# Fused attention: norms and rotations of a group in three parts, the route's steps placed earlier in a group, the next batch's statistics over four steps

**Profile.** How to read it: one execution, slowest core, us unless ns; L and a number is a source line. 1 busy time by engine, 2 the same in 40 slices (tenths; PEclk the granted TensorE clock), 3 DMA queues, 4 the chain that set the end, 5 groups by cost and what they waited for, 6 DMA issues and landing times. The chain is left out here.

```text
span 3644.6 us, 69790 instructions
## 1 busy us (share of the span) xinstructions
PE 3148.6 (86%) x20960; PEld 2715.1 (74%) x20960; DVE 2461.8 (68%) x5686; ACT 1721.7 (47%) x4049; POOL 1498.9 (41%) x2449
## 2 busy tenths in 40 slices
PE   3499999898989988998898899989876685999997
PEld 1388888787878878888787788888765454888876
DVE  2366766767777787777777677777766224777775
ACT  2255655555555544555555455555531112555554
POOL 0132332234444343335444343444421604777775
PEclk7699999999999999999999999999996676999999
DMA  8401100120100011101011120101012115999997
GB/s 276 160 31 38 40 26 26 61 82 33 47 32 35 32 55 63 65 32 44 34 35 55 35 77 32 46 32 46 17 59 93 57 70 153 237 246 239 247 239 159
DMA packets 184983, 308.74 MB, mean 85 GB/s; under 512 B 27040, under 2 KB 104736, under 8 KB 175504
## 3 DMA queue, kind: packets, MB, share of 16 engines
q1 hardware_dynamic: 132976, 220.89, 17.7%
q0 software_dynamic: 37120, 67.33, 9.8%
q10 hardware_dynamic: 14752, 18.88, 1.5%
HBM read 227.28 MB, written 79.83 MB: 84 GB/s over the span
## 5 line engine op out<-in xcount | busy, mean ns | idle before, releaser
L660 POOL TENSOR_TENSOR attnT<-scaled,attnT 128x256 fp32r<-128x256 f32 x256 | 186.9, 736 | 918.4 <-ACT attnT L746 917.8
L932 DVE TENSOR_TENSOR pT<-bank,pT 128x512 fp32r<-128x512 f32 (+3 forms) x768 | 400.6, 549 | 88.2 <-ACT pT L759 87.6
L759 ACT ACTIVATE pT<-bank 128x512 fp32r<-128x512 f32 (+3 forms) x768 | 353.5, 501 | 148.6 <-PE bank L1235 145.5
L733 ACT ACTIVATE probs<-psS,nmax 128x128 f32<-128x128 f32 (+7 forms) x512 | 388.4, 759 | 51.6 <-DVE nmax L914 51.6
L914 DVE TENSOR_REDUCE nmax<-psS 128x1 f32<-128x128 f32 (+7 forms) x512 | 383.0, 748 | 5.3 <-PE psS L1220 2.7
L1235 PE MATMUL bank<-ident,probs 128*128 128x128 f32 x2304 | 348.9, 279 | 42.1 <-DVE pT L932 41.5
L98 PE MATMUL bank<-pT,lat 128*128 128x256 f32 (+1 forms) x1280 | 369.7, 289 | 0.0
L99 PE MATMUL bank<-pT,lat 128*128 128x256 f32 (+1 forms) x1280 | 362.2, 283 | 0.0
L100 PE MATMUL bank<-pT,lat 128*128 128x256 f32 (+1 forms) x1280 | 360.4, 282 | 0.0
L714 ACT ACTIVATE sq<-bank 128x512 f32<-128x512 f32 x256 | 153.1, 598 | 407.1 <-PE bank L100 404.8
L98 PE MATMUL bank<-wqk,xnT 128*128 128x256 f32 x1024 | 303.6, 297 | 21.3 <-DVE kT L908 15.6
(11 more groups left out here) (350 smaller groups left out, 9568.8 us busy)
## 6 DMA issues: line engine op xcount, KB each, us to landing
wqk<-wqk_split SPq DMA_DIRECT2D x32, 1280.0 KB, 5.5
wvo<-wvo_split SPq DMA_DIRECT2D x32, 1024.0 KB, 4.8
gu_raw<-in_w_gate SPq DMA_DIRECT2D x64, 352.0 KB, 4.8
gu_raw<-in_w_up SPq DMA_DIRECT2D x64, 352.0 KB, 6.1
dn_raw<-in_w_down SPq DMA_DIRECT2D x64, 256.0 KB, 3.8
wqk_split<-part ACTq DMA_DIRECT2D x10, 1024.0 KB, 7.7
wvo_split<-vo ACTq DMA_DIRECT2D x16, 512.0 KB, 7.7
acc<-in_x SPq DMA_DIRECT2D x16, 512.0 KB, 5.0
```

Source lines behind the costliest of these rows:

```text
L660: nc.gpsimd.tensor_tensor(attnT[:, 1, h, at], scaled[u % 2][:], attnT[:, 0, h, at].bitcast(F32), ALU.subtract).then_inc(S["attn_low"], 1)
L733: nc.scalar.activation(probs[n % 4][:, 0:(t + 1) * P], psS[:, n % 2, 0:(t + 1) * P], ACT.Exp, bias=nmax[:, n % 4:n % 4 + 1], scale=1.0, ac ...
L759: nc.scalar.activation(pT[u % 2][:, 0, 4 * c:4 * c + k, (n % 2) * P:(n % 2 + 1) * P], psT[c][:, 0:k * P].rearrange("p (j q) -> p j q", q=P ...
L932: nc.vector.tensor_tensor(pT[u % 2][:, 1][at], psT[c][:, 0:k * P].rearrange("p (j q) -> p j q", q=P), pT[u % 2][:, 0][at].bitcast(F32), AL ...
```

**Old kernel.**

| what | before |
|---|---|
| median of 3 runs | 3652.3 us |
| the profiled execution's own time | 3646.28 us |
| its span | 3644.6 us |
| TensorE matmul busy | 3148.6 us (86%) |
| TensorE weight load busy | 2715.1 us (74%) |
| VectorE busy | 2461.8 us (68%), 5686 instructions |
| ScalarE busy | 1721.7 us (47%) |
| GpSimd busy | 1498.9 us (41%), 2449 instructions |

**Task.**

```python
x = x + attn(layernorm(x), ...)      # x: (4, 1024, 512)
x = x + ffn(layernorm(x), ...)

# attn
q = rmsnorm((x @ wq).reshape(b, s, 16, 128), q_norm_w)
latent = x @ w_kv_down                                  # 128 wide
v = latent @ wv
q = concat(rope(q[..., :64]), q[..., 64:])
k = rmsnorm(concat(rope(latent @ w_k_rope), latent @ w_k_nope), k_norm_w)
out = softmax(causal(q @ k.T / sqrt(128))) @ v
return out @ wo

# ffn, the route: 8 of 64 experts for each token
scores = sigmoid(x @ router.T); sc = scores + e_bias
# the 4 best of 8 groups of experts, by the sum of their two best; in them the 8 best experts
# weights: scores of the chosen / their sum * 2.5; each expert takes its first 256 tokens
# output: weighted silu-gated experts + one shared MLP
```

**Patch.**

- The inverse norms, the rotations and the multiplication of a group's 8 tiles of q and k come in parts of 4, 2 and 2 tiles, at steps 9, 11 and 13 (10, 11 and 13 in the last group of a batch), in place of two halves of 4 at 9 (10) and 13. Each part's rotation still stands one step behind its norm.
- In groups that route but do not open a batch, the logits move from step 4 to 5, the choice from steps 8 to 10 to steps 7 to 9, the slot matmuls and slot rows from 11 to 10, the products from 12 to 11, the sums from 14 to 12, the entries from 15 to 13. In the group that opens a batch the logits move from 7 to 8, the choice from 8 to 9, the slots from 11 to 12, the products from 12 to 13; sums and entries stay at 14 and 15.
- The statistics of the next batch's rows come in two tiles a step over steps 0 to 3, in place of four in steps 0 and 1, and their seeds and Newton steps in two halves. The transposes of these rows start at step 4, in pairs, in place of step 3.
- Two waits of TensorE are left out where another wait on the same semaphore covers them.

The diff, cut to its core:

```diff
--- before.py
+++ after.py
@@ -405,7 +405,7 @@
     probs = [sb(st, f"probs{i}", [P, w * P]) for i, w in enumerate(WIDTH)]
     pT = [sb(st, f"pT{i}", [P, 2, 2 * (i + 1 + 2) , 2 * P], F32R) for i in range(2)]
     prod = sb(st, "prod", [P, 2, 4 * 2, PAIR, ROT])
-    newt = sb(st, "newt", [P, 3, 4 * 2 * PAIR])
+    newt = sb(st, "newt", [P, 3, TILES, 2 * PAIR])
     nmax = sb(st, "nmax", [P, 4])
     rsum = sb(st, "rsum", [P, 8])
     rinv = sb(st, "rinv", [P, 8])
@@ -468,6 +468,8 @@
     NCH = CHUNK[-1]
     PAIRS = TILES // 2
     CHAIN = 18
+    PARTS = [(0, 4), (4, 6), (6, 8)]
+    NP = len(PARTS)
 
     def project_at(kind, n):
         if kind.last:
@@ -490,7 +492,10 @@
         return n if n < TILES and not kind.first else None
 
     def x_turn_at(kind, n):
-        return {3: [0], 4: [1, 2], 5: [3, 4], 6: [5, 6], 7: [7]}.get(n, []) if kind.over else []
+        return {4: [0, 1], 5: [2, 3], 6: [4, 5], 7: [6, 7]}.get(n, []) if kind.over else []
+
+    def x_stats_at(kind, n):
+        return [2 * n, 2 * n + 1] if kind.over and n < 4 else []
 
     def x_norm_at(kind, n):
         return {3: [0, 1], 4: [2, 3], 5: [4, 5], 6: [6, 7]}.get(n, []) if kind.over else []
@@ -504,17 +509,18 @@
     def rms_at(kind, n):
         if kind.last:
             return None
-        return {10: 0, 13: 1}.get(n) if kind.over else {9: 0, 13: 1}.get(n)
-
-    def front(kind):
-
-        return 3 if kind.fresh else 0
-
-    RT_TURN, RT_LOGIT, RT_CHOOSE, RT_SLOT, RT_ROWS, RT_PRODS, RT_SUMS, RT_ENTRY = 3, 4, 8, 11, 11, 12, 14, 15
-    LEVELS = {(RT_CHOOSE, 0): (0, 1), (RT_CHOOSE, 1): (2, 3), (RT_CHOOSE, 2): (4,), (RT_CHOOSE, 3): (5,), (RT_CHOOSE, 4): (6,),
-              (RT_CHOOSE + 1, 0): (7,), (RT_CHOOSE + 1, 1): (8,), (RT_CHOOSE + 1, 2): (9,), (RT_CHOOSE + 1, 3): (10,),
-              (RT_CHOOSE + 1, 4): (11, 12), (RT_CHOOSE + 2, 0): (13,), (RT_CHOOSE + 2, 1): (14,), (RT_CHOOSE + 2, 2): (15, 16),
-              (RT_CHOOSE + 2, 3): (17,), (RT_CHOOSE + 2, 4): (18,)}
+        return {10: 0, 11: 1, 13: 2}.get(n) if kind.over else {9: 0, 11: 1, 13: 2}.get(n)
+
+    Plan = namedtuple("Plan", "front normed turn logit choose slot prods sums entry")
+
+    def plan(kind):
+
+        return Plan(3, 5, 6, 8, 9, 12, 13, 14, 15) if kind.fresh else Plan(0, 2, 3, 5, 7, 10, 11, 12, 13)
+
+    LEVELS = {(0, 0): (0, 1), (0, 1): (2, 3), (0, 2): (4,), (0, 3): (5,), (0, 4): (6,),
+              (1, 0): (7,), (1, 1): (8,), (1, 2): (9,), (1, 3): (10,),
+              (1, 4): (11, 12), (2, 0): (13,), (2, 1): (14,), (2, 2): (15, 16),
+              (2, 3): (17,), (2, 4): (18,)}
     SCATTER_AT = {3: [0], 4: [1], 5: [2], 6: [3], 7: [4], 8: [5], 9: [6], 10: [7]}
 
     def bank_table(kind):
...
@@ -612,13 +618,13 @@
 
     @block.gpsimd
     def _(pool):
-        def newton_qk(G, half):
-
-            v, minus_half, t = newt[:, 0], newt[:, 2], newt[:, 1]
-            y = rn[:, 4 * half:4 * half + 4].rearrange("p t s -> p (t s)")
-            c = [newton[:, i:i + 1].to_broadcast([P, 4 * 2 * PAIR]) for i in range(2)]
-            pool.wait_ge(S["seeded"], 2 * G + half + 1)
-            newton_steps(v, minus_half, t, y, c, S["newton_chain"], (2 * G + half) * 12, S["rn_made"])
+        def newton_qk(G, i):
+
+            at = slice(*PARTS[i])
+            v, t, minus_half, y = (x.rearrange("p t s -> p (t s)") for x in (newt[:, 0, at], newt[:, 1, at], newt[:, 2, at], rn[:, at]))
+            c = [newton[:, k:k + 1].to_broadcast([P, (at.stop - at.start) * 2 * PAIR]) for k in range(2)]
+            pool.wait_ge(S["seeded"], NP * G + i + 1)
+            newton_steps(v, minus_half, t, y, c, S["newton_chain"], (NP * G + i) * 12, S["rn_made"])
 
         def newton_steps(v, minus_half, t, y, c, chain, n, made):
 
...
@@ -633,11 +639,13 @@
                 hold(pool, chain, n + 4 * i + 4)
                 nc.gpsimd.tensor_tensor(y, y, t, ALU.mult).then_inc(chain if i + 1 < NEWTON else made, 1)
 
-        def newton_x(B):
-
-            c = [newton[:, i:i + 1].to_broadcast([P, TILES]) for i in range(2)]
-            pool.wait_ge(S["ln_seeded"], B + 1)
-            newton_steps(newt1[:, 0], newt1[:, 2], newt1[:, 1], rstd[:], c, S["ln_chain"], B * 12, S["ln_rstd"])
+        def newton_x(B, q):
+
+            at = slice(4 * q, 4 * q + 4)
+            c = [newton[:, i:i + 1].to_broadcast([P, 4]) for i in range(2)]
+            pool.wait_ge(S["ln_seeded"], 2 * B + q + 1)
+            newton_steps(newt1[:, 0, at], newt1[:, 2, at], newt1[:, 1, at], rstd[:, at], c, S["ln_chain"], (2 * B + q) * 12,
+                         S["ln_rstd"])
 
         def newton_row(R):
 
...
@@ -645,11 +653,11 @@
             pool.wait_ge(S["r_seeded"], R + 1)
             newton_steps(newt2[:, 0], newt2[:, 2], newt2[:, 1], rstd2[:], c, S["r_newton"], R * 12, S["r_rstd"])
 
-        def norm_qk(G, half):
-            newton_qk(G, half)
-            pool.wait_ge(S["rope_done"], 4 * G + 2 * half + 2)
-            pool.wait_ge(S["rn_made"], 2 * G + half + 1)
-            for t in range(4 * half, 4 * half + 4):
+        def norm_qk(G, i):
+            newton_qk(G, i)
+            pool.wait_ge(S["rope_done"], 2 * (NP * G + i) + 2)
+            pool.wait_ge(S["rn_made"], NP * G + i + 1)
+            for t in range(*PARTS[i]):
                 r = rn[:, t, :].unsqueeze(2).to_broadcast([P, 2 * PAIR, DK])
                 nc.gpsimd.tensor_tensor(qk[:, t], qk[:, t], r, ALU.mult).then_inc(S["qk_normed"], 1)
 
@@ -679,23 +687,24 @@
             for n in range(STEPS):
                 if n % 2 == 0 and not (kind.first and n < 4):
                     low_values(G, n // 2 - 2) if n >= 4 else low_values(G - 1, 2 * PAIRS - 2 + n // 2)
-                if kind.over and n == 2:
-                    newton_x(b + 1)
-                if kind.route and n == front(kind) + 1:
+                if kind.over and n in (2, 4):
+                    newton_x(b + 1, n // 2 - 1)
+                if kind.route and n == plan(kind).front + 1:
                     newton_row(R)
                 if kind.route and n == min(SCATTER_AT):
                     hold(pool, S["entries_made"], 3 * (R + 1))
                 if kind.route:
                     for j in SCATTER_AT.get(n, []):
                         scatter(j)
-                if kind.route and n == RT_PRODS:
+                if kind.route and n == plan(kind).prods:
                     products(R)
                 if rms_at(kind, n) is not None:
                     norm_qk(G + 1, rms_at(kind, n))
 
-        newton_x(0)
-        norm_qk(0, 0)
-        norm_qk(0, 1)
+        for q in range(2):
+            newton_x(0, q)
+        for i in range(NP):
+            norm_qk(0, i)
         batches(pool, body)
         G = BATCH * GROUPS - 1
         low_values(G, 2 * PAIRS - 2)
...
@@ -837,19 +846,20 @@
             hold(dve, S["ln_stats"], TILES * B + t + 1)
             nc.vector.bn_aggr(mv[:, t, :], stats[:, t, :]).then_inc(S["ln_mean"], 1)
 
-        def x_seeds(B):
-            hold(dve, S["ln_mean"], TILES * B + TILES)
-            nc.vector.tensor_scalar(newt1[:, 0], mv[:, :, 1], EPS_LN, None, ALU.add).then_inc(S["ln_var"], 1)
-            hold(dve, S["ln_var"], B + 1)
-            nc.vector.tensor_scalar(newt1[:, 1].bitcast(I32), newt1[:, 0].bitcast(I32), 1, None,
+        def x_seeds(B, q):
+            at = slice(4 * q, 4 * q + 4)
+            hold(dve, S["ln_mean"], TILES * B + 4 * q + 4)
+            nc.vector.tensor_scalar(newt1[:, 0, at], mv[:, at, 1], EPS_LN, None, ALU.add).then_inc(S["ln_var"], 1)
+            hold(dve, S["ln_var"], 2 * B + q + 1)
+            nc.vector.tensor_scalar(newt1[:, 1, at].bitcast(I32), newt1[:, 0, at].bitcast(I32), 1, None,
                                     ALU.logical_shift_right).then_inc(S["ln_halved"], 1)
-            hold(dve, S["ln_halved"], B + 1)
-            nc.vector.tensor_scalar(rstd[:].bitcast(I32), newt1[:, 1].bitcast(I32), -1.0, float(0x5F3759DF), ALU.mult,
+            hold(dve, S["ln_halved"], 2 * B + q + 1)
+            nc.vector.tensor_scalar(rstd[:, at].bitcast(I32), newt1[:, 1, at].bitcast(I32), -1.0, float(0x5F3759DF), ALU.mult,
                                     ALU.add).then_inc(S["ln_seeded"], 1)
 
...
@@ -870,32 +880,35 @@
             dve.wait_ge(S["squared"], TILES * G + t + 1)
             nc.vector.tensor_reduce(ss[:, t, :], sq[:], AX.X, ALU.add).then_inc(S["sq_summed"], 1)
 
-        def rotate(G, half):
-
-            dve.wait_ge(S["qk_copied"], TILES * G + 4 * half + 4)
-            x = qk[:, 4 * half:4 * half + 4].rearrange("p t (w s) n -> p (t w) s n", s=PAIR)
+        def rotate(G, i, opening=False):
+
+            at = slice(*PARTS[i])
+            n = 2 * (at.stop - at.start)
+            dve.wait_ge(S["qk_copied"], TILES * G + at.stop)
+            if not (opening and i == 0):
+                dve.wait_ge(S["rope_done"], 2 * (NP * G + i))
+            x = qk[:, at].rearrange("p t (w s) n -> p (t w) s n", s=PAIR)
             x1, x2 = x[:, :, :, 0:ROT], x[:, :, :, HALF:HALF + ROT]
```

(123 more changed lines are left out.)

**Estimate beforehand.** TensorE, busy 86% of the span, was taken to bound the attention stage. Terms 38 + 8 + 8 - 4 - 8 = 42 us won, taken as 37 us: predicted 3615 us, range 3578 to 3655.

**Outcome.** The kernel now needs 3.3% more time.

The kernel after takes 3771.8 us (median of 4 runs, 3763.9 to 3776.8) against 3650.1 us before in the same series: a ratio of 1.0328, 95% interval [1.0301, 1.0355]. It is 122 us slower; a gain of 37 us was forecast, and the slow end of the range was 3655 us.

The account below looks back on a forecast made before the run.

Parts of the forecast that it names:

- The step that failed: Six more rotation operations per group, half-size at 250 ns: VectorE 0.4 us more a group, about 13 us, counted as 4 us lost.
- a second Newton chain falls where GpSimd idles: Newton steps of the added part on GpSimd: claimed to fall in its idle time, with no cost in the sum.
- The products' place behind the norms: Route products behind four GpSimd norms, asked for a step earlier: about 0.7 us in 21 groups, 15 us, 8 us visible.
- The gain counted on the slot matmuls, 38 us: Slot matmuls moved from step 11 to 10 in 21 route groups: 38 of 50.4 us of TensorE waits won.
- The 8 us counted for the smaller parts: Normed rows of tiles 4 to 7 in two smaller parts: about 8 us won of TensorE's 17.2 us wait.
- The 8 us counted for the next batch's transposes: Transposes of the new batch's rows one step later: about 8 us won of TensorE's 12.6 us wait.
- The strongest way to the other side: Slot matmuls' 2.4 us a fixed cost that moves along, VectorE stalling on products in each route group: about 3665 us.

**Why the prediction was wrong.**

**The main cause.** The change puts short VectorE operations beside long GpSimd instructions, and VectorE is held until GpSimd is done. With GpSimd's multiplication by the inverse norms cut from 512 to 4 columns, and not an instruction of VectorE changed, the change costs 9 us (3637.9 against 3629.0 us); without the cut it costs 122 us (3771.8 against 3650.1 us). The same cut takes 113.3 us off VectorE's busy time in the kernel after and 9.7 us in the kernel before. The place that costs most, as far as the runs separate them, is that of the seeds, the three short VectorE operations that make the first guess of a part's inverse roots. Those of the new middle part stand at step 11, where GpSimd runs the route's products or the norms. The seeds of the two smaller parts took 87.3 us in all, 64.9 us of it in the middle part; with the middle part's seeds and norm at step 12, and the same instructions, they took 35.4 us, and the kernel 3709.5 us, about 60 us less. The slot rows (VectorE's table of which expert takes which token), now right behind the rotation, are held by GpSimd's four norms too: their widest operation, the onehot, took 1420 ns on average in place of 750 ns. By itself that hold is not seen in the time: with the norms and rotations back in two halves and the route still early, the onehot took 1319 ns and the kernel only 3672.0 us.

Part by part, by the ratios to the kernel before: the third part costs about 95 us with the route early (1.0328 against 1.0067) and about 85 us with the route where it was (1.0292 against 1.0059); the spread statistics cost about 20 us (1.0059); the earlier route costs about 13 us beside three parts, hardly clear of noise, and nothing clear of noise beside two halves.

The Trainium skill, page "SBUF — State Buffer", section "Who interferes with whom", says that VectorE and GpSimd share a pair of ports by an exclusive lock, so that the one that comes second is blocked while the other's instruction runs; it counts among VectorE's contenders a scalar operation in a two-port mode, and an operation with two SBUF inputs beside a GpSimd instruction that reads SBUF. The trace agrees that one engine waits for the other, though a hold can last for more than one instruction: a seed that took 143 ns at the least lasted up to 2979 ns, and in one ordinary group it ended 0.04 us after GpSimd's second product. That it is a port which holds VectorE, no run here shows.

**How a held VectorE reached the end.** VectorE makes its low parts of the probabilities behind these operations in each step, and TensorE's next transposes wait for them. That wait went from 39.1 to 133.5 us. About half of the growth is the holds': with GpSimd's norms cut short the same wait was 84.3 us with the change and 41.8 us without, and what is left of it is nearly made up by the waits that the change does shorten. In one ordinary route group steps 12 to 15 grew by 4.5 us, and steps 0 to 11 by nothing. About 48 of the 117.5 us by which the span grew are not waiting but slower matmuls: the same 20960 matmuls were busy 3196.5 us in place of 3148.6 us. In steps 12 to 15 of that group TensorE sat idle 4.6 us in place of 1.3 us, and the granted clock was 0.91 in place of 1.00, which means that part of the stretch ran at 1.2 GHz in place of 2.4 GHz. With the cut of GpSimd's norms it was 1.00 there.

**The step that failed: "VectorE gains 0.4 us a group, about 13 us over 32, nearly all beside TensorE; I count 4 us."** (Gains here means that it has so much more work.) Two things were wrong in it. The rotations cost twice as much: all rotation operations together went from 156.3 to 184.6 us, 28 us, since an operation of 128 columns takes 280 to 300 ns and not the 250 ns assumed. This is the small error. The large one is that the added operations were priced by what they take when alone, and the place was left out; the three more seed operations of a group stood in no term at all. The sentence that "a second Newton chain falls where GpSimd idles" looked at GpSimd only. It is the seeds in front of that chain, on VectorE, that fell where GpSimd does not idle. The term was put at 4 us; the third part cost about 95 us. The products' place behind the norms was seen, but as a wait of the sums for them (8 us), which came to 22 us of VectorE in 7 waits; what the products do to a VectorE operation that does not depend on them at all was not asked. The trace of the kernel before had the sign of it: the first seed of a half, median 174 ns, had a longest of 1039 ns.

**The gain counted on the slot matmuls, 38 us, was of the right kind.** Their wait fell from 50.4 to 20.1 us, and the next projection waits 39.2 us for the slot rows, as the prediction said it would, though far more than the 12 us it allowed. With the projections' other waits, which fell by 37.2 us, the balance is 28 us. It does not show in the time: the kernel with the earlier route and the norms in two halves stands at 1.0067, the same kernel with the route where it was at 1.0059. The trace shows where it went: with the earlier route TensorE waits 69.0 us in place of 38.1 us before the transposes of the probabilities, and 29.1 us in place of 17.0 us for the normed rows.

**The 8 us counted for the smaller parts** were to be had, but not at this place. TensorE's wait for the normed rows, 17.2 us, is gone in the kernel after, and yet the six inner groups of the first batch, which have no route, took 71.5 us each against 71.8 us before (from one group's first score matmul to the next's). In them the seeds of the middle part are held by the norms of the first part, which is the likely reason. With the middle part's norm at step 12 in place of 11 they took 70.3 us, 9 us less over the six.

**The 8 us counted for the next batch's transposes were not there.** That wait was 12.6 us before and 13.0 us after. The spread statistics and what came with them, alone, made the kernel 20 us slower (ratio 1.0059 [1.0042, 1.0076]), which the prediction did not have at all. The trace shows VectorE idle for 1.7 us in rounds of the last batch's loop with nothing named that it waited for, and instruction fetches in rounds that had none before. That the fetches are the cause of these 20 us was not tried by an experiment.

**The strongest way to the other side** was put at 3665 us, by a fixed cost of the slot matmuls and VectorE's stalls on the products. The fixed cost was not there: one step earlier the slot matmuls wait at most 0.7 us in 20 of the 23 waits, in place of 2.4 us. What did end on that side, a VectorE held by GpSimd work that it does not need, was not among the terms.

**What stays open.** The kernel with the middle part at step 12 lies 63 us above the kernel before. Of these 25 us are there with two halves too, most of them the statistics'. The other 37.5 us are the third part's, though its seeds are hardly held there. Nearly all of them lie in the two middle batches (1365.8 us for their 16 groups against 1329.2 us with two halves, from first row maximum to first row maximum). In the inner groups of these batches, from the second on, every kernel with a third part fetches instructions again, and VectorE is idle 1.1 to 2.8 us at the start of each; the kernels with two halves do neither. Whether this or the added operations make the 37.5 us was not tried.

**What to carry to other kernels.**

Before a VectorE operation is added or moved, look at what GpSimd runs at that moment, whether or not the two share data: the price of a 0.15 us operation can be the rest of GpSimd's run, here up to 3 us. In a trace the sign is a longest duration far above the median for an operation of fixed size, and the test is to shorten the GpSimd instruction and leave VectorE's program alone. An engine at 70% busy is not free when the operations sit in front of what TensorE waits for; short waits of TensorE can come back a second time as a lower clock, here 48 of 117.5 us.

**What the runs showed of the hardware that was not expected.**

- A held VectorE operation was not let in between two GpSimd instructions that follow each other without a gap. The seed that started at 1179.95 us stayed held through the end of one product and the whole of the next, 2.48 us in all. The longest, at 1094.89 us, took 2979 ns, more than the two products together (1.30 + 1.31 us): it started while the instruction of a scatter ran in front of them.
- GpSimd loses too: its four norms took 4.48 us while VectorE's slot rows ran beside them, and 4.04 us in the same group of the kernel before, where the slot rows came after them.
- Instructions of a loop can be fetched again in every round. In the kernel after they are, in the inner groups of the two middle batches; in the kernel before they are not. The kernels differ in the length of VectorE's and GpSimd's programs; the profile does not say whose instructions they are. The queue of instructions with the changed count moved 0.57 MB over the kernel before and 1.03 MB over the kernel after, and from 1580 to 1900 us, about four rounds of one loop in both, it went from no packet to 19. At the start of a group VectorE was then idle 2.58 us and began a maximum whose scores had been made 3.6 us earlier (at 1647.07 us). The profile names TensorE as the releaser, which had long been done:

```profile
1646.84 0.23 PE L1236 MATMUL psS<-causal,ident_b 128*128 128x128 bf16 x1
```

```profile
1650.66 0.56 DVE L927 TENSOR_REDUCE nmax<-psS 128x1 f32<-128x384 f32 x1 [2.58 <-PE psS L1236]
```

```profile
q14 instruction: 19, 0.16, 0.2%
```
